# A two-branch graph layer on one core: four small loads merged into two late ones, x loaded in halved first pieces on two queues, and four groups taken tile by tile for both branches

### What does this kernel compute?

```python
def conv(x, a, eps, W, b):
    ax = a @ x
    h = ax + (1.0 + eps[0]) * ax
    for i in range(3):
        h = relu(h @ W[i].T + b[i])
    return h
out1 = conv(x, adj, eps1, W1, b1)
out2 = conv(x2, adj, eps2, W2, b2)
merged = concatenate((out1, out2), axis=1) @ Wm.T + bm
out = layernorm(x + merged, eps=1e-5)
```

### What does the change do?

The four small loads that GpSimd issued first are replaced by two, issued by SyncE after the weights (behind group 12): one 128 x 9 array that holds biases, eps and merge bias, and the bias row. The eight-matmul warm-up waits for zeros that GpSimd writes now instead of VectorE. The first piece of x and of x2 is cut in two pieces of two slots (128 KB each); piece 0 of x is issued by ScalarE on its own queue, and piece 0 of x2 by SyncE between the two slots of adj group 0. In groups 0 to 3 TensorE takes each slot for both branches (high parts of both, then the low part of adj for both) before the next slot. VectorE computes `gain` after its last group of chunk 0 instead of after the seventh.

```diff
 RING = 8
 LOADS = 4
 XSLOTS = 4
-XPIECES = T // XSLOTS
 XCOLS = XSLOTS * D
-XPG = XSLOTS // GSLOTS
+XPIECES = [(0, 2), (2, 2)] + [(t, XSLOTS) for t in range(XSLOTS, T, XSLOTS)]
+NPAR = 2 * LAYERS + 2 + 1
...
+def x_columns(k):
+
+    first, slots = XPIECES[k]
+    return slice(first * D, (first + slots) * D)
+
+
+def x_piece_of(t):
+
+    return next(k for k, (first, slots) in enumerate(XPIECES) if first <= t < first + slots)
+
+
+def x_pieces_from(g):
+
+    return [k for k, (first, _) in enumerate(XPIECES) if first // GSLOTS == g]
...
+        bias_sb = params_sb[:, 0:2 * LAYERS]
+        eps_sb = params_sb[:, 2 * LAYERS:2 * LAYERS + 2]
+        bm_sb = params_sb[:, 2 * LAYERS + 2:NPAR]
...
+        def x_buffer(k, b):
+
+            if b == 0:
+                return x1_sb[:, x_columns(k)]
+            if k < 2:
+                return x2_in[:, 0, x_columns(k)]
+            return x2_in[:, (k - 1) % 2, :]
+
+        def load_x(engine, k, b):
+
+            if k >= 3:
+                engine.wait_ge(x_lo_ready, 2 * (k - 2) + b + 1)
+            loaded = x_first_loaded[b][k] if k < 2 else x_loaded[b][k % 2]
+            engine.dma_start(x_buffer(k, b), x_rows[b][:, x_columns(k)]).then_inc(loaded, 16)
...
-            def load_x(j, b):
-                if j >= 2:
-                    sp.wait_ge(x_lo_ready, 2 * (j - 2) + b + 1)
-                dst = x1_sb[:, j * XCOLS:(j + 1) * XCOLS] if b == 0 else x2_in[:, j % 2, :]
-                sp.dma_start(dst, x_pieces[b][j]).then_inc(x_loaded[b][j % 2], 16)
-
-            load_x(0, 0)
-            for g in range(GROUPS):
+            def load_slot(g, u):
+                cols = slice(u * COLS, (u + 1) * COLS)
+                sp.dma_start(a_in[:, g, cols], adj_rows[g * P:(g + 1) * P, cols]
+                             ).then_inc(a_loaded[g] if u else first_loaded[g], 16)
+
+            load_slot(0, 0)
+            load_x(sp, 0, 1)
+            load_slot(0, 1)
+            for g in range(1, GROUPS):
+                for k in x_pieces_from(g):
+                    load_x(sp, k, 0)
+                    load_x(sp, k, 1)
                 if g < BY_SLOT:
-                    for u, loaded in ((0, first_loaded[g]), (1, a_loaded[g])):
-                        cols = slice(u * COLS, (u + 1) * COLS)
-                        sp.dma_start(a_in[:, g, cols], adj_rows[g * P:(g + 1) * P, cols]).then_inc(loaded, 16)
+                    load_slot(g, 0)
+                    load_slot(g, 1)
                 else:
                     load_group(0, g)
-                if g == 0:
-                    load_x(0, 1)
-                elif g % XPG == 0:
-                    load_x(g // XPG, 0)
-                    load_x(g // XPG, 1)
                 if g == 12:
                     sp.dma_start(w_in[:, :, :], wts).then_inc(w_loaded, 16)
+                    sp.dma_start(params_sb[:, :], params).then_inc(small_loaded, 16)
+                    sp.dma_start(row_in[:, :], bias_row).then_inc(small_loaded, 16)
...
-            pool.dma_start(bias_sb[:, :], bias).then_inc(small_loaded, 16)
-            pool.dma_start(eps_sb[:, :], eps.to_broadcast([P, 2])).then_inc(small_loaded, 16)
-            pool.dma_start(bm_sb[:, :], bm).then_inc(small_loaded, 16)
-            pool.dma_start(row_in[:, :], bias_row).then_inc(small_loaded, 16)
+            nc.gpsimd.memset(zeros[:, :].bitcast(F32), 0.0).then_inc(zeros_ready, 1)
...
-            pool.wait_ge(small_loaded, 64)
+            pool.wait_ge(small_loaded, 32)
...
+            def operands(b, g, u):
+                t = g * GSLOTS + u
+                return (x_hi[:, b, t * D:(t + 1) * D], x_lo[:, b, t * D:(t + 1) * D],
+                        a_hi[:, g % RING, u * COLS:(u + 1) * COLS], a_lo[:, g % RING, u * COLS:(u + 1) * COLS])
+
             def accumulate(b, c, g):
-                first = isinstance(c, int) and c == 0
-                if first:
-                    if b == 0 and g >= BY_SLOT:
+                if isinstance(c, int) and c == 0:
+                    if b == 0:
                         pe.wait_ge(a_lo_ready, g + 1)
-                    if g % XPG == 0:
-                        pe.wait_ge(x_lo_ready, 2 * (g // XPG) + b + 1)
+                    pe.wait_ge(x_lo_ready, 2 * x_piece_of(g * GSLOTS) + b + 1)
                 else:
                     if b == 0 and g % 2 == 0:
                         pe.wait_ge(a_lo_ready, c * GROUPS + g + 2)
                     if g == 0:
                         pe.wait_ge(h_ready[b], (c - 1) * STAGES + 1)
-                s = g % RING
                 for u in range(GSLOTS):
                     t = g * GSLOTS + u
-                    by_slot = first and b == 0 and g < BY_SLOT
-                    if by_slot:
-                        pe.wait_ge(a_hi_ready if u else first_hi_ready, g + 1)
-                    xh = x_hi[:, b, t * D:(t + 1) * D]
-                    xl = x_lo[:, b, t * D:(t + 1) * D]
-                    ah = a_hi[:, s, u * COLS:(u + 1) * COLS]
-                    al = a_lo[:, s, u * COLS:(u + 1) * COLS]
+                    xh, xl, ah, al = operands(b, g, u)
                     nc.tensor.matmul(acc[b][:, :], xh, ah, start=(t == 0), stop=False)
                     nc.tensor.matmul(acc[b][:, :], xl, ah, start=False, stop=False)
-                    if by_slot:
-                        pe.wait_ge(a_lo_ready if u else first_lo_ready, g + 1)
                     last = nc.tensor.matmul(acc[b][:, :], xh, al, start=False, stop=(t == T - 1))
+                return last
+
+            def accumulate_first(g):
+
+                for u in range(GSLOTS):
+                    pe.wait_ge(a_hi_ready if u else first_hi_ready, g + 1)
+                    for b in range(2):
+                        xh, xl, ah, al = operands(b, g, u)
+                        if u == 0:
+                            pe.wait_ge(x_hi_ready, 2 * x_piece_of(g * GSLOTS) + b + 1)
+                        nc.tensor.matmul(acc[b][:, :], xh, ah, start=(g == 0 and u == 0), stop=False)
+                        if u == 0:
+                            pe.wait_ge(x_lo_ready, 2 * x_piece_of(g * GSLOTS) + b + 1)
+                        nc.tensor.matmul(acc[b][:, :], xl, ah, start=False, stop=False)
+                    pe.wait_ge(a_lo_ready if u else first_lo_ready, g + 1)
+                    for b in range(2):
+                        xh, xl, ah, al = operands(b, g, u)
+                        last = nc.tensor.matmul(acc[b][:, :], xh, al, start=False, stop=False)
                 return last
...
             def chunk(c, m, lags, after=lambda left: None):
                 behind = 0
                 for s in range(GROUPS):
+                    if m is None and s < BY_SLOT:
+                        accumulate_first(s).then_inc(group_used, 1)
+                        behind += 1
+                        continue
...
-            def x_high(j, b):
-                act.wait_ge(x_loaded[b][j % 2], 16 * (j // 2 + 1))
-                src = x1_sb[:, j * XCOLS:(j + 1) * XCOLS] if b == 0 else x2_in[:, j % 2, :]
-                nc.scalar.copy(x_hi[:, b, j * XCOLS:(j + 1) * XCOLS], src).then_inc(x_hi_ready, 1)
+            def x_high(k, b):
+                if k < 2:
+                    act.wait_ge(x_first_loaded[b][k], 16)
+                else:
+                    act.wait_ge(x_loaded[b][k % 2], 16 * ((k - 2) // 2 + 1))
+                nc.scalar.copy(x_hi[:, b, x_columns(k)], x_buffer(k, b)).then_inc(x_hi_ready, 1)
 
             def a_high(c, g):
                 s = g % RING
-                if isinstance(c, int) and c == 0 and g < BY_SLOT:
-                    for u, loaded, ready in ((0, first_loaded[g], first_hi_ready), (1, a_loaded[g], a_hi_ready)):
-                        cols = slice(u * COLS, (u + 1) * COLS)
-                        act.wait_ge(loaded, 16)
-                        nc.scalar.copy(a_hi[:, s, cols], a_in[:, g, cols]).then_inc(ready, 1)
-                    return
                 act.wait_ge(a_loaded[g % LOADS], c * (16 * GROUPS // LOADS) + 16 * (g // LOADS + 1))
                 if not (isinstance(c, int) and c == 0) or g >= RING:
                     act.wait_ge(group_used, c * GROUPS + (g - RING + 1))
                 nc.scalar.copy(a_hi[:, s, :], a_in[:, g % LOADS, :]).then_inc(a_hi_ready, 1)
+
+            def slot_high(g, u):
+
+                cols = slice(u * COLS, (u + 1) * COLS)
+                act.wait_ge(a_loaded[g] if u else first_loaded[g], 16)
+                nc.scalar.copy(a_hi[:, g, cols], a_in[:, g, cols]).then_inc(a_hi_ready if u else first_hi_ready, 1)
...
-            for g in range(GROUPS):
-                if g == 0:
-                    x_high(0, 0)
-                a_high(0, g)
-                if g > 0 and g % XPG == 0:
-                    x_high(g // XPG, 0)
-                if g % XPG == 0:
-                    x_high(g // XPG, 1)
+            load_x(act, 0, 0)
+            x_high(0, 0)
+            slot_high(0, 0)
+            x_high(0, 1)
+            slot_high(0, 1)
```

(79 more changed lines are left out.)

### What does the profiler show before the change?

How to read it: one execution, slowest core, us unless ns; L and a number is a source line. 1 busy time by engine, 2 the same in 40 slices (tenths; PEclk the granted TensorE clock), 3 DMA queues, 4 the chain that set the end, 5 groups by cost and what they waited for, 6 DMA issues and landing times.

```text
span 420.8 us, 5224 instructions
## 1 busy us (share of the span) xinstructions
PE 410.4 (98%) x1807; PEld 337.3 (80%) x1807; DVE 262.2 (62%) x419; ACT 203.1 (48%) x244; POOL 13.5 (3%) x23
## 2 busy tenths in 40 slices
PE   6999999999999999999999999999999999999994
PEld 3788888888888888888888888888888888888884
DVE  2998666548663686628666296645866368564265
ACT  3886454346543563445444464435644455443032
POOL 3103000000000000000000000000000000000000
PEclk9699999999999999999999999999999999999996
DMA  6998854418643385434844266441964248540000
GB/s 215 364 398 337 289 197 137 162 52 285 197 159 131 109 289 180 153 109 170 293 143 150 100 222 252 150 150 61 312 199 150 100 134 309 165 158 8 2 26 25
DMA packets 22441, 74.06 MB, mean 176 GB/s; under 512 B 2656, under 2 KB 2912, under 8 KB 22432
## 3 DMA queue, kind: packets, MB, share of 16 engines
q1 hardware_dynamic: 21744, 72.10, 49.8%
q0 software_dynamic: 688, 1.84, 1.4%
HBM read 71.83 MB, written 2.10 MB: 176 GB/s over the span
## 4 chain that ended last, share of the span: by engine, by line
PE 96%; DMA 2%; DVE 1%; SPq 0%; ACT 0%; issue 0%; DVEq 0%
PE acc L292 28%; PE acc L293 28%; PE acc L296 28%; PE mlp L308 3%; PE mlp L309 2%; PE mlp L312 2%; DMA x_in<-x 2%; PE merged L309 1%; PE merged L308 1%; PE merged L312 1%; PE turned L335 1%; DVE normed L626 0%; SPq L217 0%; DVE x_lo L543 0%; PE acc L324 0%; ACT x_hi L448 0%
## 5 line engine op out<-in xcount | busy, mean ns | idle before, releaser
L292 PE MATMUL acc<-a_hi,x_hi 128*128 128x512 f32 x512 | 202.0, 395 | 3.3 <-DVE x_lo L543 3.0
L293 PE MATMUL acc<-a_hi,x_lo 128*128 128x512 f32 x512 | 200.7, 392 | 0.0
L296 PE MATMUL acc<-a_lo,x_hi 128*128 128x512 f32 x512 | 200.5, 392 | 0.0
L557 DVE TENSOR_TENSOR a_lo<-a_in,a_hi 128x1024 fp32r<-128x1024 f32 x124 | 151.4, 1232 | 53.0 <-ACT a_hi L461 51.6
L461 ACT CAST a_hi<-a_in 128x1024 fp32r<-128x1024 f32 x124 | 127.8, 1046 | 29.6 <-DMA a_in<-adj_t 28.1
L292 PEld LDWEIGHTS acc<-a_hi,x_hi 128*128 128x128 f32 x512 | 96.9, 189 | 25.2 <-DVE x_lo L543 4.3
L296 PEld LDWEIGHTS acc<-a_lo,x_hi 128*128 128x128 f32 x512 | 96.8, 189 | 21.3 <-DVE a_lo L553 0.6
L293 PEld LDWEIGHTS acc<-a_hi,x_lo 128*128 128x128 f32 x512 | 97.0, 189 | 20.2
L477 ACT ACTIVATE h<-mlp,bias_sb 128x512 f32<-128x512 f32 x45 | 30.9, 687 | 91.6 <-PE mlp L312 91.6
L562 DVE CAST h_hi<-h 128x512 fp32r<-128x512 f32 x60 | 25.6, 427 | 68.0 <-ACT h L477 57.9
L566 DVE TENSOR_TENSOR h_lo<-h,h_hi 128x512 fp32r<-128x512 f32 x60 | 41.5, 692 | 2.0
(11 more groups left out here) (110 smaller groups left out, 160.5 us busy)
## 6 DMA issues: line engine op xcount, KB each, us to landing
a_in<-adj_t SPq DMA_DIRECT2D x124, 512.0 KB, 4.0
x_sb<-x SPq DMA_DIRECT2D x8, 256.0 KB, 5.7
a_in<-adj_t SPq DMA_DIRECT2D x8, 256.0 KB, 7.4
x_in<-x SPq DMA_DIRECT2D x8, 256.0 KB, 6.3
out<-normed POOLq DMA_DIRECT2D x7, 256.0 KB, 3.9
w_in<-wts SPq DMA_DIRECT2D x1, 512.0 KB, 6.9
out<-normed SPq DMA_DIRECT2D x2, 128.0 KB, 1.8
bias_sb<-bias POOLq DMA_DIRECT2D x1, 3.0 KB, 3.9
```

The source lines that it names most:

```text
L292: nc.tensor.matmul(acc[b][:, :], xh, ah, start=(t == 0), stop=False)
L293: nc.tensor.matmul(acc[b][:, :], xl, ah, start=False, stop=False)
L296: last = nc.tensor.matmul(acc[b][:, :], xh, al, start=False, stop=(t == T - 1))
L557: nc.vector.tensor_tensor(a_lo[:, s, :], a_in[:, g % LOADS, :], a_hi[:, s, :].bitcast(F32), ALU.subtract).then_inc(a_lo_ready, 1)
```

### How long did it take before?

| | |
|---|---|
| time, median of 3 (lowest to highest) | 419.38 us (418.96 to 419.48) |
| span of the profiled execution | 420.8 us |
| TensorE busy | 410.4 us, 98% |
| VectorE, ScalarE busy | 262.2 us, 203.1 us |
| GpSimd busy | 13.5 us |
| mean granted TensorE clock | 0.982 |
| chain that ended last | TensorE 96%, DMA 2%, VectorE 1% |
| longest single wait of TensorE | 3.0 us |

### What was expected?

TensorE was taken to bound the kernel, hardly waiting after 11.2 us. Gap and slow clock gone, 3.0 + 2.7 us, less 1.0 us of new waits, made -4.7 us: 414.7 us, range 412.8 to 417.2.

### Did it help?

Run time went down by 0.55%.

The kernel after took 417.54 us (median; 415.87 to 418.58), beside 419.43 us for the kernel before: a ratio of 0.9945, interval 0.9925 to 0.9965. By the ratio that is 2.3 us less (1.5 to 3.1); the two medians alone are 1.9 us apart. The forecast range ended at 417.2 us, so the time lies 0.3 us outside it. The profiled execution of the kernel after had a span of 416.1 us (first to last instruction) and itself took 417.74 us; a time is nearly always about 1.7 us longer than its span. So the 420.8 us span of the profiled execution of before belongs to a time of about 422.5 us, 3 us above its median. The numbers of this study make sense only with this in mind: single executions of this kernel differ by several us.

What follows compares the result with a forecast made beforehand.

Steps and rivals of the forecast that it cites:

- idle gap of TensorE before branch 1 of group 0: TensorE stands idle 2.95 us until piece 0 of x2 has landed and been split; the change removes this, 3.0 us.
- slow clock behind the gap: After the gap 14 matmuls run at 1.2 GHz in 5.8 us; most of the 2.7 us this costs goes.
- short waits for data: Groups 0 to 2: loads take 7 to 8.8 us, TensorE needs 5.3 for groups 0 and 1; about 1 us lost.
- The slow case named in the forecast: Short waits keep all 48 matmuls of the four groups at 1.2 GHz: 9.3 us more, about 423 us; slower 0.04.
- Moving the weights' and the row's split later: Work on weights and bias row moves later, but into slack before chunk 1; no cost in the sum.

Runs made afterwards that it cites:

- zeros in the gap: Matmuls on zeros added where TensorE idled before branch 1 of group 0: 12 in the kernel before, 0.9995; 10 in before with row split moved, 0.9955 of before.

### Why the direction was right and the size wrong

The forecast was 414.7 us (412.8 to 417.2), a gain of 4.7 us; measured were 417.54 us and a gain of 2.3 us (1.5 to 3.1). Its sum was: idle gap of TensorE before branch 1 of group 0, 3.0 us; slow clock behind the gap, 2.7 us; given back by short waits for data, 1.0 us.

**The main cause of the gain is that the four small GpSimd loads no longer run beside the first big loads.** Moving them alone, with the order of the work and the pieces of x as before, gave a ratio of 0.9963 (0.9939 to 0.9987); the full change gave 0.9945 (0.9925 to 0.9965). Putting them alone back into the changed kernel left 0.9979 (0.9957 to 1.0002). The traces show how. With the order as before and the small loads early, five profiles have the DMA at 173 to 185 GB/s from 4.5 to 7.5 us, and piece 0 of x2 at hand at 8.3 to 9.8 us; with the small loads late it moved 268 GB/s, and the piece was there at 7.4 us. The changed kernel moved 289 GB/s, and 129 with the small loads put back; the first half piece of x2 came at 5.3 us in both, but ScalarE could begin the second tile of adj only at 7.27 us instead of 5.61. The start of group 4 on TensorE orders the four combinations, one profiled execution each, two for the kernel before:

| small loads | order and pieces as before | tile by tile, halved pieces |
|---|---|---|
| early, by GpSimd | 23.53 and 21.31 us | 20.52 us |
| late, by SyncE | 18.41 us | 18.08 us |

By this table the new order and the pieces bring 0.8 us or more with the small loads early and 0.3 us once they are late. The times don't show that part clear of noise: the medians are 417.39 us with the small loads alone late and 417.54 us with the whole change.

**Idle gap less new waits: borne out.** The forecast netted 2.0 us. The gap was 2.95 and 2.60 us in the two profiles of before and is gone after; the waits given back were 0.2, 0.2 and 0.6 us, the 1.0 us expected. Executions with nearly the same mean clock differ by as much: at 0.997 or more the mean spans were 416.9 us (11 executions of before) and 415.0 us (6 of after), at 0.990 to 0.991 they were 418.0 us (18) and 416.2 us (6), so 1.8 to 1.9 us. This second reading is weaker, since the clock column can miss a slow stretch near the start (below).

**Slow clock behind the gap: the step that failed, by its size.** The forecast took 2.7 us from a stretch of 14 matmuls at 1.2 GHz in one profiled execution and subtracted it from the median of other executions. That execution was an unusually long one (span 420.8 us; median of 69 others 417.9, ten of them 420.3 or more). In a second profile of the same kernel the stretch was 7 matmuls, 1.6 us. TensorE reached group 4 at 21.31 us there and not at 23.53, so the change put it 3.2 us ahead of that execution and not 5.45.

Over all executions the clock column gives less still. The mean clock went from 0.9914 before to 0.9936 after. A fit through 143 executions of the kernels of this study, one level for each kernel and one common slope, gives 0.61 us of span for each us of span lost in the clock column ((1 - clock) x 417 us). By it the clock was worth (0.9936 - 0.9914) x 417 x 0.61 = 0.6 us on the mean, and the sum would be 3.0 - 1.0 + 0.6 = 2.6 us, inside the measured interval. This 0.6 us is an estimate and no more. The fit tells what went together, not what caused what; with 14 executions of after the difference of the mean clocks is not clear of zero (-0.0003 to 0.0046 when drawn again and again from the executions); and the column is incomplete. With only GpSimd's split of the bias row moved, one profile has matmuls 0.43 us apart in group 0 and from 10.26 to 13.67 us, where the column reads 1.00. That stretch cost 13.67 - 9.67 - 9 x 0.22 = 2.0 us behind a gap of 0.72 us. So how much slow clock behind the gap is usual stays open between 0.6 and about 2 us.

The Trainium skill, page "TensorE: Matmul & The Clock Gate", section "What's actually happening", says that the number of slow matmuls at the start of one kernel differs from run to run, and names 6, 11 and 14. The traces show such a spread behind a gap too: 14 and 7 matmuls, after gaps of 2.95 and 2.60 us.

**A loss at the end that the sum had no term for.** From the start of group 4 on, six profiles of this study took 396.1 to 396.4 us, that of before 397.3 and that of after 398.0, with a granted clock of 0.66 from 405 to 410 us. So 1.6 to 1.9 us of what this execution had won was gone at its end. Of 14 executions after, 7 had a mean clock below 0.994, of 69 before 34; whether the change makes the slow stretch at the end more or less likely was not tested.

**The pair of profiles hid the error.** Their spans differ by 420.8 - 416.1 = 4.7 us, just the forecast. That is luck: the execution of before was an unusual one, and that of after lost time at its end.

**The slow case named in the forecast** (about 423 us, all four groups at 1.2 GHz) did not appear: from 5.9 us on the matmuls of the first four groups start 0.23 us apart, but for the waits. Moving the weights' and the row's split later cost nothing visible: up to 400 us the only waits of TensorE that the profile lists behind the warm-up were those of 0.2, 0.2 and 0.6 us.

**What stays open.** Very low clocks went with an idle TensorE: with zeros in the gap none of 24 executions had a mean clock below 0.985, without them 14 of 81 did (10 of 69 of before, 4 of 12 with the row split moved). But filling the gap gave nothing measurable in the kernel before (0.9995 of it, 0.9963 to 1.0027), while with the row split moved it took the median from 420.70 to 418.63 us, 0.5%. So the price of the slow clock in time is not settled. Which of the four small loads, or what about them (issued by GpSimd, a few bytes for each partition), holds up the others was not tried. The Trainium skill, page "DMA: Bandwidth & Descriptors", section "Specifications", gives 512 bytes as the least size for full rate, with a read-modify-write below it. These loads bring such packets, but no run here isolates them: of 416 packets under 512 B in the first 20 us of before, 318 were still there with the small loads late.

### What carries over to other kernels?

Before a term is taken from one profiled execution, compare its own time with the median: if it is 3 us above, some of its rows (here half of the slow-clock stretch) belong to that execution and not to the kernel. Price a gap by its idle time, and give a slow clock after it only the part that is usual over many executions; read it from the spacing of the matmuls, since the clock column can miss it. Keep tiny loads that nobody needs yet away from the first big loads: here moving them gave 0.37%, and the order and the size of the big ones nothing more that is clear of noise.

### What did the runs show that was not expected?

A GpSimd operation on a single partition slows VectorE on all 128. In the second profile of before, GpSimd's split of the 1x640 bias row runs from 10.25 to 13.23 us, and beside it VectorE's four subtractions take 4.37 us:

```profile
10.02 4.37 DVE L538 TENSOR_TENSOR a_lo<-a_in,a_hi 128x512 fp32r<-128x512 f32 x4
...
10.25 1.02 POOL L236 CAST row_hi<-row_in 1x640 fp32r<-1x640 f32 x1 [5.55 <-DMA row_in<-bias_row]
...
11.36 1.87 POOL L238 TENSOR_TENSOR row_lo<-row_in,row_hi 1x640 fp32r<-1x640 f32 x1
```

With that split moved away they took 2.74 us. One of the four took 2.04 us, close to the 1.87 us of GpSimd's subtraction. This agrees with the Trainium skill, page "SBUF — State Buffer", section "SBUF: two separate sides", by which the two engines share a port pair that one of them holds for a whole instruction. Yet it was not on the path of that execution: TensorE has no wait between its gap and group 4, and moving the split alone gave no gain (1.0012 of before, 0.9973 to 1.0050). Once TensorE ran at full clock behind the gap, with zeros in it, the same slow subtractions made it wait for 0.52 us.
